# Weighted sum over eight experts: 32 small instructions per chunk, or four wide products and one strided reduce

### Which function is being tuned?

```python
def _L2_ffn_ref(x, ...):                      # here: 8192 tokens, D = 128, E = 8, TOPK = 2
    ...
    x1 = x + silu(pointwise(depthwise_conv(x)))
    logits = jnp.einsum('bsd,ed->bse', x1, router_w) + router_b
    top_v, top_i = lax.top_k(logits, TOPK)
    top_w = jax.nn.softmax(top_v, axis=-1)
    rw = jnp.sum(jax.nn.one_hot(top_i, E, dtype=x1.dtype) * top_w[..., None], axis=-2)
    ye = jax.nn.silu(jnp.einsum('bsd,eod->bseo', x1, expert_w) + expert_b)
    combined = jnp.einsum('bse,bseo->bso', rw, ye)          # <- the change
    moe_out = jnp.einsum('bsd,od->bso', combined, out_w) + out_b
    h = _rmsnorm(x1 + moe_out, norm_w)
    ...                                       # a small feed-forward, residual, layer norm
```

### What does the change do?

In every chunk each tile's [8, 128] expert outputs are multiplied in place by the tile's eight weights, spread over the 128 columns, in one instruction of 1024 elements. Then one reduce over the expert axis, read through a rearranged access pattern, makes `combined` of all four tiles from 4096 elements. The two waits on `comb_done` on TensorE and ScalarE count one step per chunk in place of eight; there is one new semaphore between the products and the reduce.

```diff
             def combine(c):
                 p = c % 2
                 dve.wait_ge(mix_done, c + 1)
-                dve.wait_ge(expert_done, 2 * PER * (c + 1))
+                for k in range(PER):
+                    dve.wait_ge(expert_done, 2 * (PER * c + k + 1))
+                    dve.tensor_tensor(expert_out[:, p, k, :, :], expert_out[:, p, k, :, :],
+                                      spread_last(mix[:, p, k, :], D), ALU.mult).then_inc(weighed, 1)
                 if c >= 2:
                     dve.wait_ge(combT_ready, c - 1)
-                for e in range(E):
-                    if e:
-                        dve.wait_ge(comb_done, E * c + e)
-                    for k in range(PER):
-                        w = mix[:, p, k, e:e + 1]
-                        if e == 0:
-                            last = dve.tensor_scalar(combined[:, p, k, :], expert_out[:, p, k, e, :], w, None, ALU.mult)
-                        else:
-                            last = dve.scalar_tensor_tensor(combined[:, p, k, :], expert_out[:, p, k, e, :], w,
-                                                            combined[:, p, k, :], ALU.mult, ALU.add)
-                    last.then_inc(comb_done, 1)
+                dve.wait_ge(weighed, PER * (c + 1))
+                dve.tensor_reduce(combined[:, p, :, :], expert_out[:, p, :, :, :].rearrange("p k e d -> p k d e"),
+                                  AX_X, ALU.add).then_inc(comb_done, 1)
```

```diff
             def turn_combined(c):
-                pe.wait_ge(comb_done, E * c + E)
+                pe.wait_ge(comb_done, c + 1)
...
             def experts_silu(c, tiles):
                 for k in tiles:
                     if c >= 2:
-                        act.wait_ge(comb_done, E * (c - 1))
+                        act.wait_ge(comb_done, c - 1)
```

More of the change, by code:

```diff
@@ L3001, in conv_moe @@
         expert_ready, expert_done = sem("experts_ready"), sem("experts_done")
-        comb_done = sem("combined")
+        weighed, comb_done = sem("experts_weighed"), sem("combined")
         combT_ready, combT_copied, z_ready, squared = sem("combT_ready"), sem("combT_copied"), sem("z_ready"), sem("squared")
```

### What did one profiled run look like?

How to read it: one execution, slowest core, us unless ns; L and a number is a source line. 1 busy time by engine, 2 the same in 40 slices (tenths; PEclk the granted TensorE clock), 3 DMA queues, 4 the chain that set the end, 5 groups by cost and what they waited for, 6 DMA issues and landing times. The chain is left out here.

```text
span 3463.2 us, 83326 instructions
## 1 busy us (share of the span) xinstructions
PE 2800.7 (81%) x28622; PEld 1991.1 (57%) x28638; DVE 2189.8 (63%) x5986; ACT 1821.4 (53%) x3448; POOL 1835.0 (53%) x1742
## 2 busy tenths in 40 slices
PE   2999858988888799826459997996988669996993
PEld 2999746745555466514336664664445436664893
DVE  3122466568887588751458886777899767886124
ACT  0555446445555566502136665775566767662551
POOL 5742764357776555444655545664033755554626
PEclk9999989989998899955579998998899989997997
DMA  9888612001100221117411112221000011222884
GB/s 334 264 261 243 194 50 12 3 27 41 39 36 37 70 78 64 61 51 187 128 41 51 61 46 95 81 88 58 1 1 1 3 29 57 77 67 82 249 255 121
DMA packets 325161, 315.42 MB, mean 91 GB/s; under 512 B 111350, under 2 KB 244889, under 8 KB 324508
## 3 DMA queue, kind: packets, MB, share of 16 engines
q1 hardware_dynamic: 283244, 261.98, 24.6%
q0 software_dynamic: 16384, 33.59, 3.3%
q10 hardware_dynamic: 25264, 16.40, 1.6%
HBM read 167.28 MB, written 60.69 MB: 66 GB/s over the span
## 5 line engine op out<-in xcount | busy, mean ns | idle before, releaser
L938 DVE TENSOR_TENSOR moe_first_tile_y<-moe_first_out_ps,moe_first_expert_w 128x256 f32<-128x256 f32 x85 | 36.0, 424 | 245.5 <-PE moe_first_out_ps L1074 245.5
L1871 POOL TENSOR_TENSOR causal_k_blocks<-causal_k_T,headmask 128x1024 f32<-128x1024 f32 x64 | 121.4, 1899 | 99.6 <-PE causal_scores L1481 94.0
L1871 POOL TENSOR_TENSOR alibi_k_blocks<-alibi_k_T,headmask 128x1024 f32<-128x1024 f32 x64 | 121.3, 1897 | 94.8 <-PE alibi_scores L1481 91.0
L796 POOL DMA_INDIRECT moe_first_token_y<-slot_y,moe_first_slots x128 | 125.2, 978 | 82.4 <-DMA slot_y<-moe_first_tile_y 44.1
L1074 PEld LDWEIGHTS moe_first_out_ps<-moe_first_expert_w,moe_first_hid 128*128 128x128 f32 x1360 | 164.9, 192 | 4.3
L1871 POOL TENSOR_TENSOR full_k_blocks<-full_k_T,headmask 128x1024 f32<-128x1024 f32 x64 | 120.8, 1898 | 85.0 <-PE full_scores L1481 80.0
L1074 PE MATMUL moe_first_out_ps<-moe_first_expert_w,moe_first_hid 128*128 128x128 f32 x1360 | 165.2, 275 | 0.0
L1147 POOL DMA_INDIRECT slot_x<-x_tok,moe_first_slots x128 | 123.9, 968 | 67.3 <-issue 38.1
L3164 PE MATMUL L_ffn_experts<-weights_odd,x_T 128*128 128x512 f32 x256 | 143.1, 643 | 12.4 <-ACT L_ffn_expert_out L3264 11.3
L1871 POOL TENSOR_TENSOR keys_k_blocks<-keys_k_T,headmask 128x1024 f32<-128x1024 f32 x64 | 120.9, 1900 | 46.0 <-PE keys_scores L1481 42.4
L3087 DVE SCALAR_TENSOR_TENSOR L_ffn_combined<-L_ffn_expert_out,L_ffn_mix,L_ffn_combined 128x128 f32<-128x128 f32 x448 | 138.9, 372 | 4.0
(11 more groups left out here) (580 smaller groups left out, 9079.8 us busy)
## 6 DMA issues: line engine op xcount, KB each, us to landing
moe_first_expert_w<-in_L_attn_experts SPq DMA_DIRECT2D x85, 578.0 KB
moe_last_expert_w<-in_L_ffn_experts SPq DMA_DIRECT2D x53, 578.0 KB
moe_first_tile_x<-slot_x SPq DMA_DIRECT2D x85, 128.0 KB, 4.7
slot_y<-moe_first_tile_y SPq DMA_DIRECT2D x85, 128.0 KB
slot_x<-blank ACTq DMA_DIRECT2D x2, 4992.0 KB, 40.4
L_ffn_tile_x<-slot_x SPq DMA_DIRECT2D x32, 256.0 KB, 3.4
slot_y<-L_ffn_tile_y SPq DMA_DIRECT2D x32, 256.0 KB
moe_last_tile_x<-slot_x SPq DMA_DIRECT2D x53, 128.0 KB, 4.0
```

Of the source, the lines that this page charges most:

```text
L796: pool.indirect_dma_start(y_in[:, p, k, r, :], None, slot_y[part][0:NTS[part] * SLOT_TILE, :], bass.IndirectOffsetOnAxis(slots[:, part, r, ...
L938: dve.tensor_tensor(y_out[:, q, :, :], out_bank[j % 2][:, 0:SLOT_TILE].rearrange("p (s d) -> p s d", s=SPAN), over(wall[:, j % RING, 2 * F ...
L1871: pool.tensor_tensor(k_blocks[:, t.p, :, :], keys.to_broadcast([128, 8, TILE]), lanes.to_broadcast([128, 8, TILE]), ALU.mult).then_inc(spr ...
```

### What were the times without the change?

| | before |
|---|---|
| time, median of 3 runs | 3467.42 us |
| the profiled execution's own time | 3465.11 us |
| its span | 3463.2 us |
| granted TensorE clock, mean | 0.895 |
| TensorE busy | 2800.7 us (81%) |
| VectorE busy | 2189.8 us (63%) |
| ScalarE busy | 1821.4 us (53%) |
| GpSimd busy | 1835.0 us (53%) |
| the 448 multiply-adds of the combine | 138.9 us, 372 ns each |
| first to last instruction of the combine | 2441.1 to 2715.2 us |

### Did it help?

Change in run time: +0.96%.

The change made the kernel slower: 3496.47 us median of 4 runs (3492.26 to 3506.8) against 3467.53 us (3454.39 to 3469.43), a ratio of 1.0096 with a 95% interval of 1.0063 to 1.0129, which is 22 to 45 us. The medians differ by 28.9 us. The interval lies clear of 1, so the kernel is slower, by less than 2%.

A forecast was written before the change was run, and what follows sets the result against it. VectorE was taken to bound the kernel in the middle of the conv-and-experts sublayer. Products 5.6 us plus reduce 7.1 us make 12.7 against 10.05 us, 43 us over 16 chunks: 3508 us, 8 chances in 10 for 3464 to 3530 us.

The forecast's parts named there:

- VectorE paces the turn, so the combine's time reaches the end: Middle of conv-and-experts sublayer: VectorE busy 38.67 of 40 us, so a chunk's combine change reaches the end almost in full.
- The price of the step: Reduce over the expert axis, elements 512 bytes apart: 1.7 ns each, 7.1 us for 4096, against 4.4 us in order.
- The four products: New combine's four products of 1024 elements: about 1.13 us each back to back, 5.6 us with the GpSimd collision.
- the collision with GpSimd's add: At the start of a chunk's products, a GpSimd add running at the same moment costs 1.1 us.
- The new combine of a middle chunk: Products plus reduce, 5.6 + 7.1 = 12.7 us against 10.05 us before, 2.7 us more.
- 16 times 2.7 us, 43 us: All 16 chunks' combines: each loses 2.7 us, 43 us over the kernel, giving about 3508 us.
- The rival: a single strided stream is free, and the time does not change: Reduce as quick as ordered, 4.4 us; combine 10.0 us, nothing changes; chance of a time within 0.5% 0.24.

### Why was the prediction right?

The prediction was 3508 us, between 3464 and 3530 us, and slower by over 0.5% as the likeliest case; the kernel took 3496.47 us. The main cause of the outcome is the one that the prediction's sum carried: the reduce reads each next element 512 bytes on, and takes 7.16 us for 4096 elements. With the same reduce read in order (it then sums the wrong numbers) it took 4.42 us and the kernel 3458.0 us, 0.28% below the kernel before in place of 0.96% above it. With the right sums kept, and ScalarE writing its output so that the reduce reads neighbours, the reduce took 4.42 us as well and the kernel 3458.56 us.

- **VectorE paces the turn, so the combine's time reaches the end.** Right. VectorE was busy 38.67 of 40 us in the middle turns before and 38.96 after, the turn went from 19.7 to 22.5 us, and the stretch of the 16 combines grew by 36.6 us while the combines themselves grew by 36.7. TensorE's wait for the combined rows, which the prediction took from lines that show only VectorE and GpSimd, is in the traces: 29.5 us of its matmuls' idle time before and 56.1 after.
- **The price of the step.** The prediction took 1.7 ns an element from a product of 1024 elements in another sublayer that reads one operand across its layout (1900 ns against 1226), and came to 7.1 us; measured were 7.16 us. It left open whether a single strided stream might be as quick as an ordered one. It is not: the reduce has one stream and pays as the product with two did.
- **The four products.** 4.5 us and 1.1 us for the collision with GpSimd's add were estimated, 5.6 us in all; measured were 5.69 us in the middle turns and 4.62 us in the first six, where there is no collision. The 1.13 us for one product had no row behind it (its row had 1226 ns); four back to back took 1.16 us each.
- **The new combine of a middle chunk.** 12.7 us against 10.05 us was forecast, 12.9 us against 10.1 us measured.
- **16 times 2.7 us, 43 us.** This term was too large. It took one middle chunk for all sixteen. In chunks 0 to 11 the difference was indeed 2.8 us each, 33.4 us; in the last four it was 3.3 us altogether, because there the multiply-adds of the kernel before ran beside three GpSimd adds and took 12.2 us a chunk with the scalings, a cost that the products and the reduce met far less. The sum is 36.7 us, not 43. The cost of the step alone is 43.9 us (311.1 us of combines with the step, 267.2 us with the ordered reduce), and against the small multiply-adds of the kernel before the change gives 7 us of it back. That the GpSimd adds stretch those multiply-adds is read from the two timelines, where both run at the same moment; it was not tried by moving the adds.
- **From 36.6 us of combines to 28.9 us between the medians.** The prediction let a chunk's loss reach the end almost in full. In the two profiled executions the kernel after is 0.5 us ahead when the first combine starts and 36.1 us behind when the last one ends. It is 34.4 us behind at the last scan instruction of the next sublayer, 34.0 when the last mixture of experts starts to send out its rows, and 30.4 at the end of the span. So the loss leaves the changed sublayer whole, and about 2 and 4 us of it return in two sublayers that the change does not touch. Why they return was not tried, and the ratio's interval, 22 to 45 us, holds 36.6 as well.
- **The rival: a single strided stream is free, and the time does not change.** It had its chance because no row of the kernel before had such a reduce. With the step changed from chunk to chunk, a reduce of 4096 elements took 4.42 us at 4 and 8 bytes and 7.0 to 7.6 us at 16 to 512 bytes, so 512 bytes is not a special distance: everything from 16 bytes on is dear. The Trainium skill, SBUF — State Buffer, section Door 1: The DMA port swizzle, says that a read needs at least two hits in each line of 16 bytes for full bandwidth. By that rule, the trace agrees: 8 bytes give two hits and cost nothing.

### What carries over to other kernels?

Before 32 small instructions become a few wide ones, count the elements and not only the instructions, and look at the step of the innermost axis: with 16 bytes or more from one f32 element to the next VectorE's reduce took 1.7 to 1.9 ns an element in place of 1.08. The new form passes over the 4096 elements of a chunk twice, and that alone used up what the 27 saved instructions gave: with the reduce read in order the combine of an early chunk took 9.1 us, as before the change. The step came on top. When an axis has to be read across its layout, look for an engine with room in the turn to write it the right way round: ScalarE's activations took 0.51 us more each for that and the kernel lost nothing. And a term that is measured in one turn of a pipeline holds for the turns that have the same neighbours; look at the first and the last turns as well.

### What did the runs show of the hardware?

- The step price is a cliff and not a slope: 4.42 us at 8 bytes, 7.43 us at 16 bytes, and 7.0 to 7.6 us from there to 512 bytes, with 16 and 32 bytes slightly dearer (7.4 to 7.6 us) than 64 bytes and more (7.0 to 7.3 us). Why the short steps are the dearest was not tried.
- A write at a step costs ScalarE too: 512 elements at a step of 32 bytes took 1109 ns in place of 597, which is 1.0 ns more for each element, a larger factor (1.86) than the reduce's 1.62.
- The slow and the ordered reduce differ in steadiness: the ordered one took 4.419 to 4.421 us in all 16 chunks, the one at 512 bytes 7.06 to 7.29 us.
- A multiply-add of 128 elements took 8.19 us for 28, or 0.29 us each, with GpSimd idle, and 11.13 us for 28 with three GpSimd adds beside it. The products of the kernel after pass part of such a meeting on to GpSimd: in the last chunks its first add took 2.25 us beside them and 1.39 us beside the multiply-adds.
